# A ViT block with a mixture of experts: the adds of weighted expert results and the gate's weights computed by GpSimd instead of VectorE

**Profile.** One profiled execution on the slowest core, in us unless ns is written; L12 is line 12 of the kernel. 1 busy time (PEld: TensorE's weight loads), 2 busy tenths in 40 slices (PEclk: granted clock), 3 DMA queues, 4 the chain that ended last, 5 costly groups with the idle time before them and its releaser, 6 DMA issues.

```text
span 4253.0 us, 71626 instructions
## 1 busy us (share of the span) xinstructions
PE 4115.4 (97%) x26944; PEld 2948.4 (69%) x26944; DVE 2784.8 (65%) x4231; ACT 2130.2 (50%) x3009; POOL 1424.0 (33%) x1693
## 2 busy tenths in 40 slices
PE   6799999999999999999999999999999999999999
PEld 3467776777767677767777776777677776767777
DVE  4567666666676676666666766766666666667664
ACT  3444555445554445554455544455544555544552
POOL 3133333333333333333332333333333333333333
PEclk7799999999999999999999999999999999999999
DMA  3122222222222222222222222222222222222222
GB/s 110 31 68 63 72 71 71 73 63 71 66 78 71 70 66 69 71 71 76 61 71 71 73 71 71 67 71 69 73 74 62 70 73 74 71 68 67 62 74 75
DMA packets 510786, 297.52 MB, mean 70 GB/s; under 512 B 27824, under 2 KB 501616, under 8 KB 509936
## 3 DMA queue, kind: packets, MB, share of 16 engines
q1 hardware_dynamic: 507424, 292.85, 23.3%
q10 hardware_dynamic: 3024, 0.09, 0.0%
HBM read 279.93 MB, written 12.91 MB: 69 GB/s over the span
## 4 chain that ended last, share of the span: by engine, by line
PE 75%; DVE 12%; issue 9%; ACT 2%; POOL 2%; DMA 0%; ACTq 0%; DVEq 0%; POOLq 0%; SPq 0%
PE ps L894 26%; PE ps L924 22%; PE ps L951 5%; PE ps L967 4%; PE ps L936 4%; PE ps L1026 3%; PE ps L985 3%; PE ps L1035 3%; DVE w_e L724 2%; PE ps L1043 2%; DVE probs L600 2%; DVE lows L671 2%; PE ps L876 1%; DVE k_one L662 1%; ACT probs L434 1%
## 5 line engine op out<-in xcount | busy, mean ns | idle before, releaser
L894 PE MATMUL ps<-xn,w1s 128*128 128x394 f32 x4096 | 1577.0, 507 | 1.8 <-DVE den L610 1.8
L386 POOL TENSOR_TENSOR hT<-hT 128x394 f32<-128x394 f32 x512 | 599.0, 1170 | 1938.9 <-ACT hT L528 1214.6
L528 ACT ACTIVATE hT<-ps,b1s 128x394 f32<-128x394 f32 x1024 | 603.5, 589 | 1177.4 <-PE ps L894 1172.6
L894 PEld LDWEIGHTS ps<-xn,w1s 128*128 128x128 f32 x4096 | 727.5, 190 | 486.1 <-issue 117.6
L924 PEld LDWEIGHTS ps<-hT,w_s 128*128 128x128 f32 x4096 | 704.8, 189 | 146.6 <-POOL hT L388 2.3
L600 DVE SCALAR_TENSOR_TENSOR probs<-probs,ps 99x788 f32<-99x788 f32 x512 | 483.3, 970 | 473.1 <-ACT probs L434 473.1
L924 PE MATMUL ps<-hT,w_s 128*128 128x197 f32 x4096 | 765.8, 329 | 1.4 <-POOL hT L388 1.4
L671 DVE TENSOR_REDUCE lows<-ps 99x8 f32<-99x1576 f32 (+1 forms) x256 | 460.0, 1798 | 359.7 <-PE ps L951 356.4
L924 PEld LDWEIGHTS ps<-hT,w_a 128*128 128x128 f32 x3072 | 526.8, 189 | 134.0 <-DVE yw L742 34.1
L924 PE MATMUL ps<-hT,w_a 128*128 128x197 f32 x3072 | 577.9, 331 | 14.9 <-DVE yw L742 14.9
L439 ACT ACTIVATE probs<-probs 99x1576 f32<-99x1576 f32 x256 | 388.5, 1518 | 225.1 <-DVE probs L600 225.1
(11 more groups left out here) (96 smaller groups left out, 3817.6 us busy)
## 6 DMA issues: line engine op xcount, KB each, us to landing
w1s<-in_w SPq DMA_DIRECT2D x1024, 128.0 KB, 2.3
w_a<-in_w SPq DMA_DIRECT2D x384, 256.0 KB, 2.9
x<-in_xT SPq DMA_DIRECT2D x31, 1188.0 KB, 5.5
out_rows<-rows SPq DMA_DIRECT2D x64, 99.0 KB
out_rows<-rows SPq DMA_DIRECT2D x64, 98.0 KB
hT<-in_w SPq DMA_DIRECT2D x4, 1024.0 KB, 10.2
x<-in_xT SPq DMA_DIRECT2D x6, 198.0 KB, 4.3
wtok<-in_w_tok SPq DMA_DIRECT2D x6, 128.0 KB, 3.8
```

Of the source, the lines that this page charges most:

```text
L386: nc.gpsimd.tensor_tensor(t13(c), b[:, :, 1, :], b[:, 0], ALU.subtract).then_inc(t_ready, 1)
L528: nc.scalar.activation(hidden(c)[:, half], two(ps[:, U0 + up_turn(j) % 2, 0:N]), ACT.Relu, bias=b1s[:, e, g + half * COUPLES:g + half * CO ...
L894: ins = mm(ps[:, U0 + up_turn(j) % 2, 0:N], w1s[:, g, kk, half * P:(half + 1) * P], xn2[:, n % 2, kk, :], start=kk == 0, stop=kk == DK - 1)
```

**Timings so far.**

- time, median of 3 runs: 4254.23 us (4253.67 to 4254.46)
- the profiled execution: time: 4255.13 us
- its span in the trace: 4253.0 us
- TensorE busy: 4115.4 us, 97%
- VectorE busy: 2784.8 us, 65%
- ScalarE busy: 2130.2 us, 50%
- GpSimd busy: 1424.0 us, 33%
- mean granted TensorE clock: 0.988 of full speed

**Reference program.**

```python
# attention: 16 heads, softmax replaced by a rational "stablemax3", residual added
h = h + attention(layernorm(h))
# experts, on x = layernorm(h)
u = sigmoid(x @ Wu + bu)[..., 0]                      # one gate value per token
k = clip(ceil(u * 4), 1, 4)
hid = relu(einsum('bsd,edf->bsef', x, W1) + b1)       # 4 experts, 1024 hidden
y = einsum('bsef,efd->bsed', hid, W2) + b2
for i in range(1, 5):                                 # rank i of token s is expert (s+i-1) % 4
    y_i = y[expert (s + i - 1) % 4]
    w = where(k >= i, u / i, 0)
    out = out + w * y_i
h = h + out
```

**Patch.** GpSimd gets the weights' making (`gates`) and the adds of weighted results (`y_added`). The weights of ranks 2 to 4 are now made by a compare and scaling of the logit into `u`, and two plain multiplies of it with `ez`, since GpSimd's form for two tensors has one operation. GpSimd does them behind the hidden sums of place 5, the adds of half 0 behind the hidden sums of place s % 4 = 3, those of half 1 behind place s % 4 = 0. VectorE's queue loses both, and its `after_c` of place 14 moves ahead of `low(f, 6)`. TensorE, ScalarE and SyncE have the same instructions in the same order.

```diff
@@ gpsimd
+            def gates(n):
+                pool.wait_ge(gate, at(n, 8, 2))
+                wait(pool, yw_ready, 2 * n * E)
...
+                nc.gpsimd.tensor_copy(weights(0, E), places(ez[:], 0, E))
+                for i, above in ((1, -LN3), (2, 0.0), (3, LN3)):
+                    pool.wait_ge(gate, at(n, 8, 2 * i))
+                    nc.gpsimd.tensor_scalar(u[:], zb[:], above, 1.0 / (i + 1), ALU.is_gt, ALU.mult).then_inc(gate, 1)
+                    pool.wait_ge(gate, at(n, 8, 2 * i + 1))
+                    for first, place, count in ((i * 2 * GP, 0, E - i), (E - i, E - i, i)):
+                        ins = nc.gpsimd.tensor_tensor(weights(first, count), places(ez[:], place, count), places(u[:], place, count), ALU.mult)
+                    ins.then_inc(gate, 1)
+            def y_added(x, m):
+                pool.wait_ge(yw_ready, at(x, 2, m + 1))
+                part = h2[:, x // E % 2, m, 0:N]
+                nc.gpsimd.tensor_tensor(part, part, yw[:, m, :], ALU.add).then_inc(y_ready, 1)
...
                     if has_n:
                         hidden_sums(n * UNITS // 2 + s)
+                    x = n * E + s // 4 - 1
+                    if s % 4 == 3 and (has_n and x >= 0 or s == 3 and has_t):
+                        y_added(x, 0)
+                    if s % 4 == 0 and (has_n and x >= 1 or s in (0, 4) and has_t):
+                        y_added(x - 1, 1)
+                    if s == 5 and has_n:
+                        gates(n)
@@ vector
-            def gates(n, ranks):
...
-            def y_added(x, m):
...
                 def late(s):
                     x = (n * E + s // 4) - 1
-                    if s % 4 == 0 and (has_n and x >= 1 or s in (0, 4) and has_t):
-                        y_added(x - 1, 1)
                     if s % 4 == 3 and (has_n and x >= 0 or s < 4 and has_t):
                         y_weighted(x, 0)
-                        y_added(x, 0)
...
-                    if k == 6 and has_n:
-                        gates(n, (2, 3))
...
-                    if k == 5 and has_n:
-                        gates(n, (0, 1))
                 for k in range(8):
-                    if k < 6 and k != 3:
+                    if k < 7 and k != 3:
                         early(8 + k)
...
-                    if k >= 6:
-                        early(8 + k)
+                    if k == 7:
+                        early(15)
```

More of the change, by code:

```diff
@@ L392, in hidden_sums, with places, weights @@
                 nc.gpsimd.tensor_tensor(t4(c), b[:, 0, 1, :], b[:, 1, 0, :], ALU.subtract).then_inc(t_ready, 1)
+            def gates(n):
+                pool.wait_ge(gate, at(n, 8, 2))
+                wait(pool, yw_ready, 2 * n * E)
+                def places(flat, first, count):
+                    return flat.rearrange("p (q r) -> p r q", r=E)[:, first:first + count, :]
+                def weights(first, count):
+                    return w_e[:, first:first + count * (2 * GP + 1)].rearrange("p (r x) -> p r x", x=2 * GP + 1)[:, :, 0:2 * GP:E]
+                nc.gpsimd.tensor_copy(weights(0, E), places(ez[:], 0, E))
[10 more added lines that the diff above has]
+                nc.gpsimd.tensor_tensor(part, part, yw[:, m, :], ALU.add).then_inc(y_ready, 1)
             def step(pair, has_b, has_f, has_n, has_t):
-                b, f, n = pair, pair + 1, pair - 1
+                b, f, n, t = pair, pair + 1, pair - 1, pair - 2
                 for s in range(16):
@@ L767, in y_weighted @@
                                                op0=ALU.add, op1=ALU.mult).then_inc(yw_ready, 1)
-            def y_added(x, m):
-                dve.wait_ge(yw_ready, at(x, 2, m + 1))
-                part = h2[:, x // E % 2, m, 0:N]
-                nc.vector.tensor_tensor(part, part, yw[:, m, :], ALU.add).then_inc(y_ready, 1)
             def step(pair, has_b, has_f, has_n, has_t):
```

**After the run.** New time over old: 0.990, so faster.

The changed kernel takes 4211.75 us (median of 4 runs, 4211.08 to 4211.95) against 4253.95 us before (4 runs, 4253.6 to 4254.46): ratio 0.990, 95% interval 0.9883 to 0.9918. That is 42.2 us less; the forecast was 4209.

What follows compares the result with a forecast made beforehand. TensorE, 97% busy, was taken as the bound, so only its waits ending with VectorE could pay: 4255.1 - 42.6 (first wait) - 3 (second) = 4209.5, less 0.9 over the median, forecast 4209 us; range 4188 to 4238.

Steps and rivals of the forecast that it cites:

- TensorE's two waits: TensorE waits for the keys' copy (39.6 us) and after_c (14.9 us), 30 times each; together cap the gain near 55 us.
- First wait: Place 6, scores waiting for the keys' copy: freeing VectorE's queue ends it, 1.42 us a turn, 42.6 us off.
- cover of 0.15 us at ScalarE: Place 6, behind the scores: ScalarE is busy until 2038.96, moved scores end at 2039.11, just enough cover.
- rival B: First gain given back behind place 6's scores: 4233 us if half, 4250 if nearly all; chance 0.16.
- Second wait: Place 14, after_c: its 0.50 us wait goes, 0.5 to 0.8 appears at the minima's transposing; 3 us booked.
- Rival A: Both TensorE waits pay in full: 4197 us, down to 4187 with a shorter norm; chance 0.10.
- GpSimd's gate, 5 to 6 us: Ten gate instructions behind place 5's sums on GpSimd: 5 to 6 us estimated, 6 taken, wholly hidden.
- deadline of 17.5 us: Next expert's product 1 needs place 7's first sums; GpSimd's gate may take 17.5 us before it costs TensorE.
- 12 cycles an element: Skill's cost of data-dependent branching on GpSimd; if compares worked so, 12 us for three, gate about 16 us.
- The two engines hold each other up: GpSimd and VectorE contend for SBUF: line 392 goes from 0.540 to 2.042 us, VectorE's norm takes 1.61.
- Ends: Program's end, where TensorE waits for the last add, now on GpSimd: 0 change, within 0.5 us.
- Rival C: GpSimd's gate becomes the bound from 18.9 us on: 4350 us at 22 us, about 4570 at 29; chance 0.08.

Runs made afterwards that it cites:

- e3: Kernel before with only the adds given to GpSimd and after_c of place 14 moved early, gate left on VectorE: 4253.1 us, ratio 0.9998.
- e2: Kernel before with only the gate's weights given to GpSimd, adds on VectorE and after_c at its old place: 4212.89 us, ratio 0.9903.
- e1: Kernel before with the weights of ranks 3 and 4 made behind place 6's keys' copy on VectorE, nothing on GpSimd: 4211.29 us, ratio 0.990.
- e11: Kernel before with three VectorE moves, nothing on GpSimd: ranks 3 and 4 behind the keys' copy, after_c early, last minimum ahead of gate's sum: 4190.39 us.
- e4: Changed kernel with after_c of place 14 put back behind the norm: 4213.59 us, ratio 0.9904.
- e5: Changed kernel with the last row minimum ahead of the gate's sum in VectorE's queue, except in the first step: 4191.53 us, ratio 0.9851.
- e6: Changed kernel with GpSimd's gate done twice in a row in every step, 23.3 us long: 4492.66 us, ratio 1.0558.
- e9: Changed kernel with the last pair's gate alone made by VectorE at the old places: 4206.00 us, ratio 0.9885.
- e7: Adds on GpSimd and last minimum ahead of the gate's sum, but the gate on VectorE in pieces in places 4 to 6: 4186.21 us, ratio 0.9842.
- e8: Changed kernel with six more GpSimd instruction forms on a scratch tile in place 9 of every step: 4208.8 us, one run.

**Why the prediction was right, and where it was off.**

- *TensorE's two waits are all that can pay.* Right: VectorE lost 313.6 us of busy time and the span 42.8; e3 took 142 us off VectorE for nothing. The size was off, about 400 us being forecast: the adds' own records sum to 215.0 us, but neighbouring records of VectorE overlap, and e3 shows 142.1 us of union gone with them, e2 168.4 with the gate.
- *First wait, 1.42 us a turn, 42.6 us.* Right in place and size: e1, which removes this alone, makes the turn 129.71 - 128.30 = 1.41 us shorter. The cover of 0.15 us at ScalarE held: it waited 0.23 us for the scores in the changed kernel's timeline (2016.19, line 467), so rival B did not come. The moved gate gives 0.17 us more than that (e2, 128.13), most likely for the cause under e11; this I had not seen.
- *Second wait: the saving turns into a wait for the minima.* Right: 20.0 us, 33 times, forecast 15 to 24. Its size was booked as 0.1 us a turn; e4 has 0.05 and e3 0.03. Rival A fell with these and with e5, which shows what it would have taken: the minimum ahead of the gate's sum, 0.7 us a turn.
- *GpSimd's gate, 5 to 6 us.* The mis-sized term: 11.6 us. Three compare-and-scales were taken as fills of 0.433 us and took 1.55 (+3.4 us), the stepping multiplies 1.39, 0.94 and 0.56 where the formula of the sums gives 0.76, 0.54 and 0.33 (+2.5 us for the six), the copy 0.95 for 0.43 (+0.5). It cost the steady part nothing, since the deadline of 17.5 us was right: e6 ran 23.3 us and TensorE waited 6.0. The only one-input row at hand, a fill, was no guide to a compare or a stepping copy, as the prediction itself feared.
- *The Trainium skill's 12 cycles an element for branching* (GPSIMD Engine Reference, Elementwise side-by-side) and the page's 1.2 GHz give, as an estimate, 4 us for a compare over 400 columns. The trace has 1.55 us, so 12 cycles an element do not hold for this compare.
- *The two engines hold each other up.* Shown for the norm's last instruction, which reads two tensors in SBUF. Its durations (ns, lowest, median and highest) in the kernel before:

```profile
L655 DVE TENSOR_TENSOR xn<-hc,rstd x32: 978/1610/1615, 156.2 to 4147.3; 128x788 f32<-128x788 f32 x32
```

It takes 0.98 us at 156.2, where GpSimd is idle, and 1.61 in the steady turns beside the sums. The prediction's other number is weaker: the 2.04 us sums of line 392 stand, once a turn, beside line 671, a row minimum that reads PSUM, with the add of line 772 queued behind it, so they do not show by themselves that two SBUF inputs are the reason.
- *Ends: 0 within 0.5 us.* Wrong by about 5.6 us: I had looked at the last add alone, and that part held (3.1 us of waiting instead of 2.73). In the last step TensorE has no attention between the experts, places follow each other faster, and the deadline is about 7.8 us, shorter than 11.6. TensorE waits 3.58 us and then works at half clock for a while; e9 gets 5.6 (trace) to 5.75 us (medians) back. With a gate of 6 us this end would have been covered, so it is the same error twice.
- *Sum.* 42.6 for the first wait, 5 for the 0.17 us a turn, 1.5 for the second wait, less 5.6 at the end, make 43.5 us; measured are 42.2. The mechanism of the forecast is right, but that its 45.6 stands so close is in part luck: a missed gain (5 us) stands against a missed loss (5.6 us) and an over-booked gain (3 us booked, 1.5 there).
- *Rival C, the gate as the bound,* has its mechanism confirmed by e6 and its price too low. Its rule (what the gate takes over 18.9 us) gives 4.4 us a turn against the kernel before for the 23.3 us of e6, and 6.8 are measured (136.53 against 129.71), since a wait that long also costs TensorE's clock.

**What to carry to other kernels.**

When one engine is full, ask of each of its waits what stands ahead of the releaser in that engine's queue: here one move behind the keys' copy (e1) was worth as much as giving 480 us of work to another engine. Of a saved wait, look for the next thing that the waiting engine will meet and subtract its slack before booking anything; where nothing is left, the fix is at that next thing (e5). A deadline read from the steady part does not hold in the last step, where cover is missing. The best version here, the change with the last minimum ahead of the gate's sum and the last pair's gate on VectorE, takes 4184.7 us, 1.6% below the kernel before and 27 us below the change. With the gate on VectorE in better places it is 4186.2 (e7), and with nothing given to GpSimd 4190.4 (e11).

**What the runs showed of the hardware.**

- On GpSimd, 400 columns of float32 take 0.524 us with multiply and add, 1.22 us with a multiply alone, 1.55 to 1.70 us with compare and multiply (e8, one run, means of 32 and 96 records). The form decides, not the count of operations.
- Reading and writing every fourth column takes GpSimd 0.95 against 0.52 us for a copy of 400, and 1.33 against 0.82 us for a product of 300.
- TensorE idle for 6.01 us was granted 0.50 of its clock behind it, and idle for 3.58 us 0.53; the first eight matmuls then took 3.00 and 2.79 us instead of 1.50. Behind the 1.34 us waits of the kernel before the clock stayed at 1.00.
- VectorE's product of two SBUF tensors of 128x788 takes 0.98 us with GpSimd idle and 1.61 us beside GpSimd's sums (line 655).
